# A graph network on one core: each finished tile is stored in seven parts during the next tile

### What is the reference?

```python
x = _layernorm(x + L0(x, src, dst))               # EDGE: mean over edges, linear
x = _layernorm(x + L1(x, src, dst, edge_weight))  # GCN:  weighted sum, scaled by degree, tanh
x = _layernorm(x + L2(x, src, dst))               # NORM: sum, scaled by degree, linear
x = _layernorm(x + L3(x, edge_weight, src, dst))  # BI:   weighted sum, two linear branches
# the sum at the core of each layer:
jax.ops.segment_sum(weight[:, None] * x[src], dst, num_segments=12500)
```

### Which lines change?

Where SyncE stored a finished tile with one transfer, it now begins seven, each over 1,792 of the 12,544 columns. Part c is begun once 2c units of the next tile have been evicted; the parts of the very last tile go out at once. A part adds 16 to the semaphore, so the waits for a landed store count 112 a tile.

```diff
+    STORES = 7
+    STORED = 16 * STORES
     AW = T * P
+    PART = AW // STORES
...
                         if st.within(0, T):
-                            sp.wait_ge(L[n].evicted, st.lin(UNITS, UNITS))
-                            sp.dma_start(tile_of(store, st),
-                                         A[st.j % 2].rearrange("p t d -> p (t d)")).then_inc(L[n].stored[st.j % 2], 16)
+                            for c in range(STORES):
+                                later = UNITS if st.at(T - 1) else UNITS + 2 * c
+                                sp.wait_ge(L[n].evicted, st.lin(UNITS, later))
+                                part = slice(c * PART, (c + 1) * PART)
+                                sp.dma_start(tile_of(store, st)[:, part],
+                                             A[st.j % 2].rearrange("p t d -> p (t d)")[:, part]
+                                             ).then_inc(L[n].stored[st.j % 2], 16)
...
                         if st.within(2, T):
                             act.wait_ge(L[n].main, st.lin(1, -1))
-                            act.wait_ge(L[n].stored[st.j % 2], st.turns(2, 16, 0))
+                            act.wait_ge(L[n].stored[st.j % 2], st.turns(2, STORED, 0))
```

More of the change, by code:

```diff
@@ L468, in step_of @@
                                     sp.wait_ge(L[GCN].main, T)
-                                    sp.wait_ge(L[GCN].stored[0], 16 * (T // 2))
-                                    sp.wait_ge(L[GCN].stored[1], 16 * (T // 2))
+                                    sp.wait_ge(L[GCN].stored[0], STORED * (T // 2))
+                                    sp.wait_ge(L[GCN].stored[1], STORED * (T // 2))
                                     sp.wait_ge(L[GCN].moved, 16 * PAIRS + 16)
@@ L578, in evict @@
                             act.wait_ge(L[n].main, st.lin(1, -1))
-                            act.wait_ge(L[n].stored[st.j % 2], st.turns(2, 16, 0))
+                            act.wait_ge(L[n].stored[st.j % 2], st.turns(2, STORED, 0))
                         elif n == GCN:
                             act.wait_ge(L[EDGE].main, T)
-                            act.wait_ge(L[EDGE].stored[0], 16 * (T // 2))
-                            act.wait_ge(L[EDGE].stored[1], 16 * (T // 2))
+                            act.wait_ge(L[EDGE].stored[0], STORED * (T // 2))
+                            act.wait_ge(L[EDGE].stored[1], STORED * (T // 2))
                     nc.scalar.activation(
```

### Where does the old version spend its time?

One profiled execution on the slowest core, in us unless ns is written; L12 is line 12 of the kernel. 1 busy time (PEld: TensorE's weight loads), 2 busy tenths in 40 slices (PEclk: granted clock), 3 DMA queues, 4 the chain that ended last, 5 costly groups with the idle time before them and its releaser, 6 DMA issues.

```text
span 7167.3 us, 244005 instructions
## 1 busy us (share of the span) xinstructions
PE 5900.8 (82%) x109827; PEld 5318.3 (74%) x109827; DVE 3516.9 (49%) x6114; ACT 2728.5 (38%) x3811; POOL 120.5 (2%) x121
## 2 busy tenths in 40 slices
PE   4388888888888888888888888879999888888887
PEld 3376676667677777777777777769999878877787
DVE  5865565555667776766677776651111111111111
ACT  1477777777644444444444444440000000000000
POOL 3300000000000000000000000000000000000000
PEclk6699999999999999999999999989999999999999
DMA  6554444444455555555555555559999999999998
GB/s 138 200 210 188 203 203 186 196 192 203 190 238 225 237 230 229 238 227 225 225 225 230 238 230 234 225 226 420 398 397 396 373 428 418 419 420 425 420 419 367
DMA packets 219260, 1987.45 MB, mean 277 GB/s; under 512 B 91220, under 2 KB 138228, under 8 KB 142932
## 3 DMA queue, kind: packets, MB, share of 16 engines
q1 hardware_dynamic: 168432, 1946.27, 65.5%
q0 software_dynamic: 6272, 19.27, 0.9%
q10 hardware_dynamic: 43619, 6.77, 0.6%
HBM read 1004.06 MB, written 978.09 MB: 277 GB/s over the span
## 4 chain that ended last, share of the span: by engine, by line
PE 70%; DMA 12%; issue 11%; ACT 4%; DVE 2%; ACTq 1%; SPq 0%; DVEq 0%
PE main L1150 25%; PE main L1146 23%; PE form L1168 18%; DMA big<-weights 11%; ACT big L584 3%; PE turned_ps L1123 1%; PE mixed_ps L1142 1%; PE form L1090 1%; PE mixed_ps L1131 1%; ACT hot L549 0%; DVE hot L878 0%; PE form L1083 0%; DMA planes_d<-plane_st 0%; ACT L565 0%; DMA big<-counts 0%
## 5 line engine op out<-in xcount | busy, mean ns | idle before, releaser
L584 ACT ACTIVATE big<-form 128x784 bf16<-128x784 f32 (+1 forms) x3136 | 2434.9, 822 | 1869.5 <-PE form L1168 1857.7
L1168 PE MATMUL form<-hot 64*128 64x98 bf16 x50176 | 1571.2, 210 | 587.6 <-issue 401.6
L1168 PEld LDWEIGHTS form<-hot 64*128 64x128 bf16 x50176 | 1248.1, 97 | 923.7 <-issue 635.3
L875 DVE TENSOR_TENSOR hot<-iota_bf,code_tile 128x1568 bf16<-128x1568 bf16 x784 | 764.1, 975 | 1508.2 <-PE form L1168 1503.6
L1146 PE MATMUL main<-big 128*128 128x192 bf16 x16072 | 1475.3, 249 | 25.4 <-DMA big<-counts 21.7
L1150 PE MATMUL main<-big,XS 128*64 128x128 f32 x19208 | 1319.2, 289 | 183.8 <-issue 183.8
L1150 PE MATMUL main<-big,X 128*64 128x128 f32 x19208 | 1181.6, 283 | 249.9 <-DMA big<-weights 148.3
L1146 PEld LDWEIGHTS main<-big 128*128 128x128 bf16 x16072 | 1310.2, 99 | 88.2 <-issue 27.6
L1150 PEld LDWEIGHTS main<-big,X 128*64 128x64 f32 x19208 | 1116.6, 143 | 295.1 <-issue 143.7
L1150 PEld LDWEIGHTS main<-big,XS 128*64 128x64 f32 x19208 | 1126.5, 144 | 262.2 <-issue 204.1
L887 DVE TENSOR_TENSOR hot<-hot,code_tile 128x1568 bf16<-128x1568 bf16 x1176 | 1100.1, 968 | 0.0
(11 more groups left out here) (143 smaller groups left out, 1751.8 us busy)
## 6 DMA issues: line engine op xcount, KB each, us to landing
weights<-big SPq DMA_DIRECT2D x98, 6272.0 KB, 18.4
big<-weights SPq DMA_DIRECT2D x196, 3136.0 KB, 23.3
counts<-big SPq DMA_DIRECT2D x98, 3136.0 KB, 10.8
big<-counts SPq DMA_DIRECT2D x132, 1568.0 KB, 8.6
hot<-counts SPq DMA_DIRECT2D x64, 1568.0 KB, 8.4
codes<-hot SPq DMA_DIRECT2D x7, 2240.0 KB, 9.4
code_tile<-codes SPq DMA_DIRECT2D x98, 160.0 KB, 2.2
code_tile<-codes SPq DMA_DIRECT2D x98, 64.0 KB, 2.4
```

The source lines that it names most:

```text
L584: nc.scalar.activation(A[st.j % 2][:, :, u * UNIT:(u + 1) * UNIT].rearrange("p t (c e) -> p t c e", e=2), F[u % 2][:, :, :].rearrange("p e ...
L875: nc.vector.tensor_tensor(cells(one_hi[par]), lanes(T), against(1, T), ALU.is_equal).then_inc(L[n].hi_hot, 1)
L1168: formed = nc.tensor.matmul(F[u % 2][:, e, c * P:c * P + T], one_lo[par][rows, col, :], marks[rows, col, :], start=(k == 0), stop=(n == ED ...
```

### How fast was the old version?

| what | value |
|---|---|
| time, median of 3 runs (7161.84 to 7172.09) | 7164.16 us |
| the profiled execution: its own time, its span | 7169.05 us, 7167.3 us |
| TensorE busy, weight loads busy | 5900.8 us (82%), 5318.3 us (74%) |
| VectorE, ScalarE busy | 3516.9 us (49%), 2728.5 us (38%) |
| mean granted TensorE clock | 0.922 |
| chain that ended last | PE 70%, DMA 12%, issue 11%, ACT 4%, DVE 2% |
| SyncE's queue q1 | 168,432 packets, 1946.27 MB, 65.5% of 16 DMA engines |
| instruction queue q8 | 912 packets, 14.94 MB, 0.8% |
| stores counts<-big, weights<-big | 98 each, 3,136 and 6,272 KB, 10.8 and 18.4 us to landing |

### What was expected?

The prediction took TensorE to set the pace in the two stages that build and store tiles; 7164 us less 346 + 64 = 410 us of pauses gave 6754, plus 16 for late buffers: 6770 us, range 6670 to 6990.

### What happened to the run time?

| what | before | after |
|---|---|---|
| time, median | 7163.0 us (7160.48 to 7172.09) | 6616.51 us (6614.56 to 6621.39) |
| profiled execution: its own time, its span | 7169.05, 7167.3 us | 6616.3, 6614.5 us |
| TensorE busy | 5900.8 us (82%) | 5772.6 us (87%) |
| mean granted TensorE clock | 0.922 | 0.961 |

What follows compares the result with a forecast made beforehand.

Steps and rivals of the forecast that it cites:

- blocks of instructions waiting behind the store: GCN stage: TensorE's 446 us of issue pauses, 4.6 us for each of 98 tiles, read as instruction blocks queued behind store packets.
- 446 us in GCN to fall to about 100: GCN stage: shorter rows and at most a seventh of a tile queued save 346 us of TensorE's pauses; loop starts stay.
- 139 in EDGE to about 75: EDGE stage, with rows half as long: TensorE's pauses for issue shrink by 64 us.
- Its sum: Whole kernel: 7164 - 410 = 6754 us, plus 16 us for late buffers, predicted 6770 us.
- 16 us for late buffers: Added to the whole kernel's time for buffers that come free late now and then: 16 us.
- its way to a slower kernel: Pauses independent of the store, last part landing 1 us late in each of 196 tiles: 7360 us; chance of slower 0.07.
- 4.6 were forecast: Landing of the last part: about 4.6 us, with five evictions, about 7 us of a 24 us tile, left for it.
- short rows and less outstanding: Stores: rows cut to 7,168 and 3,584 bytes, at most a seventh of a tile queued, some 2.6 us of transfer.
- NORM and BI at their times: Last two stages: times unchanged; their pauses for issue were 101.4 us.

### Why was the prediction wrong in size and right in direction?

The main cause of the measured gain: TensorE's instructions come in blocks over DMA, as the stores do, and a whole tile stored at once held those blocks back until TensorE ran dry. Begun one by one through the next tile, the seven parts leave gaps. TensorE's pauses in the GCN stage fell from 446.0 to 67.1 us, and with the seven parts begun all at once they were back at 412.5 us and the kernel at 7077.15 us, against 6616.51 with the parts spread and 7163.0 with one transfer. That TensorE waits for a block is shown by the trace of the kernel before: of its 136 pauses over 1.5 us in that stage 132 end 1.0 to 1.8 us after a 16 KB packet of the instruction queue has passed, and 121 begin while a store's packets move. That small DMA work on another queue is held up by a store was measured with a 16 KB copy, which took up to 10.7 us beside the single store and at most 6.3 beside the parts. How the store holds a block back inside the DMA engines stays open.

Point by point:

- The forecast put TensorE's pauses down to blocks of instructions waiting behind the store. This held, by the packets of the instruction queue just told.
- It expected 446 us in GCN to fall to about 100 and 139 in EDGE to about 75, 410 us together. Measured: 67.1 and 81.8, which is 436.5 us together. This term was 26 us too small.
- Its sum took off the pauses, added 16 us for late buffers and held nothing else, so TensorE's busy time was kept without a word. This is the step that failed: a term put at nothing without a reason, and measured at 134.7 us. A pause can lower the granted clock behind it. In GCN the clock was 0.92 before and 0.98 after, and the same matmuls took 134.7 us less. With 453 us of pauses made by hand in the changed kernel, the busy time rose by 204 us at a clock of 0.89. With this term the forecast of 6770 us becomes 6635; the kernel takes 6616.5. The rest is small and of both signs: 26 us more off the pauses, the 16 us that were not paid and 12 us more in EDGE, against 28 us of longer waits for evictions; some 8 us stay unaccounted for.
- It added 16 us for buffers that come free late, and its way to a slower kernel was a last part that lands 1 us late in every tile. Neither came. Measured: ScalarE waited for a part's landing 2.4 us in all, 5 times, in EDGE alone. The parts of GCN landed in 4.9 us (4.6 were forecast).
- It gave short rows and less outstanding as one reason. They are two: the cut into short rows, with all seven parts begun at once, is worth 91 us, the spread in time the other 461.
- It kept NORM and BI at their times: 2345.3 before, 2345.0 after.
- It did not count what came back: with TensorE faster, its forming matmuls waited 27.6 us longer for evictions in GCN.

The range began at 6670 us, 100 below a sum that lacked the clock's share of 134.7; with it the range would have held the result.

### What carries over to other kernels?

When TensorE's idle time is put down to "issue", look whether it lies inside large transfers, at how many instructions apart, and whether it ends just after a packet of the instruction queue; a large store that nobody waits for can still stop an engine by holding back its instructions, and beginning it in parts over the time at hand cost next to nothing here, since the last part landed before its buffer was needed (2.4 us of waits in all). Cutting it up without spreading it gave a sixth of the gain (91 of some 550 us), and spreading it in parts of 16 partitions each made the kernel 25% slower. When pauses of TensorE are removed, add what the clock gives back: here 135 us on 379.

### What did the runs show of the hardware?

- Each of the 912 packets of the instruction queue is 16,384 bytes and moves in about 1 us. TensorE went on 1.0 to 1.8 us after the end of such a packet in 132 of 136 pauses of the GCN stage before.
- A transfer of 784 KB from 16 partitions took 13.0 us to land while others like it were under way, one of 896 KB from 128 partitions 4.9 us.
- Seven short transfers begun together held up TensorE nearly as one long one did (412.5 and 446.0 us of pauses), though another queue's small copy does get in ahead of the end of a store: begun 3 us after it, it landed at about 13 us, the store at 18.4. Why short rows help it so little stays open. The Trainium skill, page "DMA: Bandwidth & Descriptors", section "Queues, rings and completion order", has each engine take turns between queues, a packet at a time. By that rule seven parts should have let the blocks in sooner than one transfer, if each part is at least a packet of its own; the runs gave 34 us of pauses for it.
- A pause of 2.73 us was followed by a granted clock of 0.50 over the next 2.2 us, while another of 2.96 us, ending at 3545.13, was followed by 3 us at 1.00: the cost of one pause varies. That of about a hundred or more added up to about 35 to 45 us for each 100 us of pauses (134.7 on 378.9, 204 on 453).
